# Attention and FFN layer: squares of o to SBUF, a moved look, and one low half on another engine

## The edit

The square of o writes its unused elementwise result to a new SBUF tile in bf16 instead of to o's own PSUM bank, so `freed["o"]` is given by the copy, and the squares have the semaphore `o_squared`, on which the gates wait. ScalarE's look at up0 moves from chunk 1 to the last chunk, behind `high("up1")`. The last chunk's second low half is computed by VectorE, not by GpSimd.

```diff
@@ semaphores and tiles
-        o_copied, r_ready, g_done = sem("o_copied"), sem("r_ready"), sem("g_done")
+        o_squared, r_ready, g_done = sem("o_squared"), sem("r_ready"), sem("g_done")
+        square_junk = ctx.enter_context(nc.sbuf_tensor("square_junk", [P, D], BF16))
@@ o_out, ScalarE
-                copy(o_sb[:, c % 2, :], bank_of["o", c][:]).then_inc(o_copied, 1)
-
-                act.wait_ge(o_copied, c + 1)
-                nc.scalar.activation(bank_of["o", c][:], o_sb[:, c % 2, :], ACT.Square,
-                                     accum_out=ss_o[:, c:c + 1]).then_inc(freed["o"], 1)
+                copy(o_sb[:, c % 2, :], bank_of["o", c][:]).then_inc(freed["o"], 1)
+
+                act.wait_ge(freed["o"], c + 1)
+                if c >= 1:
+                    act.wait_ge(o_squared, c)
+                nc.scalar.activation(square_junk[:], o_sb[:, c % 2, :], ACT.Square,
+                                     accum_out=ss_o[:, c:c + 1]).then_inc(o_squared, 1)
@@ the loop over chunks, ScalarE
-                if c == 1:
-                    look("up0")
...
                 if c == NT - 1:
                     high("up1")
+                    look("up0")
@@ gates, VectorE
-                dve.wait_ge(freed["o"], c + 1)
+                dve.wait_ge(o_squared, c + 1)
@@ the loop over chunks, VectorE
                 p_low(c, 0)
-                if c == 1:
+                if c in (1, NT - 1):
                     p_low(c, 1)
@@ gates, GpSimd
-                pool.wait_ge(freed["o"], c + 1)
+                pool.wait_ge(o_squared, c + 1)
@@ the loop over chunks, GpSimd
-                if c != 1:
+                if c in (0, 2):
                     p_low(c)
```

## The program it belongs to

```python
qkvu = layernorm(x) @ W_qkvu.T;  q, k = silu(q), silu(k)
# per block: decayed scores inside the block, and a decayed state kv from all earlier blocks
o = (q * q_decay) @ kv + ((q @ k.T) * diag_decay) @ v
kv = block_decay * kv + (k * k_decay).T @ v
o = o * rsqrt(mean(o * o, axis=-1) + 1e-6)
x = x + (u * o) @ W_out.T
n = layernorm(x)
x = x + ((silu(n @ gate_w.T * gate_s) * (n @ up_w.T * up_s)) @ down_w.T) * down_s
```

## Where the time went without the edit

| | |
|---|---|
| time, median of 3 runs | 200.08 us (199.9 to 202.14) |
| the profiled execution | 200.49 us, span of its slowest core (core 1) 198.7 us |
| spans of the eight cores | 194.7 to 198.7 us |
| PE, DVE, ACT, POOL busy | 177.1, 155.5, 134.4, 49.3 us |
| granted TensorE clock, core 1 | 0.980 |

### Profiler output for the unedited kernel

How to read it: one execution, slowest core, us unless ns; L and a number is a source line. 1 busy time by engine, 2 the same in 40 slices (tenths; PEclk the granted TensorE clock), 3 DMA queues, 4 the chain that set the end, 5 groups by cost and what they waited for, 6 DMA issues and landing times.

```text
span 198.7 us, 3724 instructions; the slowest of 8 cores (194.7 to 198.7 us)
## 1 busy us (share of the span) xinstructions
PE 177.1 (89%) x1352; PEld 117.4 (59%) x1352; DVE 155.5 (78%) x360; ACT 134.4 (68%) x261; POOL 49.3 (25%) x65
## 2 busy tenths in 40 slices
PE   7969898999999779999978999967999869599992
PEld 7953444655444334678774467736989668436551
DVE  2589789978993988797989999999788776892055
ACT  3789898796999474499969568996684696600000
POOL 2024040899003505570678700000000000000000
PEclk9999999999999969999999999999999999969998
DMA  5899805004257686993011045506000000000014
GB/s 107 257 278 332 292 12 211 3 0 160 66 200 165 152 190 150 270 331 95 30 56 53 2 150 223 158 0 214 5 0 3 3 3 0 3 3 3 0 46 168
DMA packets 8582, 21.83 MB, mean 110 GB/s; under 512 B 1008, under 2 KB 4336, under 8 KB 7408
## 3 DMA queue, kind: packets, MB, share of 16 engines
q1 hardware_dynamic: 8416, 21.50, 35.3%
q10 hardware_dynamic: 144, 0.02, 0.1%
HBM read 17.32 MB, written 1.05 MB: 92 GB/s over the span
## 4 chain that ended last, share of the span: by engine, by line
DVE 30%; PE 29%; ACT 19%; issue 8%; POOL 7%; DMA 4%; SPq 1%; POOLq 0%; DVEq 0%; ACTq 0%
PE main L434 9%; PE main L720 5%; DVE kvq_up L1087 4%; DMA raw<-w_k 4%; PE sc_ps L720 4%; DVE kd_region L1337 3%; PE main L564 3%; ACT att_h L737 2%; ACT stacks L737 2%; POOL rms L1469 2%; PE sc_ps L564 2%; ACT kvq_up L754 2%; ACT kvq_up L737 1%; DVE u_sb L1372 1%; DVE att_h L1329 1%
## 5 line engine op out<-in xcount | busy, mean ns | idle before, releaser
L471 PE MATMUL main<-xto_region,kvq_up 128*128 128x512 f16 x84 | 18.4, 379 | 0.0
L564 PE MATMUL main<-pre_v,gate_region 128*128 128x256 f16 x88 | 13.2, 272 | 3.1 <-issue 3.1
L434 PE MATMUL main<-kvq_up,xto_region 128*128 128x512 f16 x48 | 12.7, 422 | 2.2 <-DVE sc_up L1103 2.2
L564 PE MATMUL sc_ps<-pre_v,gate_region 128*128 128x256 f16 x88 | 13.3, 272 | 0.7 <-issue 0.7
L471 PEld LDWEIGHTS main<-xto_region,kvq_up 128*128 128x128 f16 x84 | 8.2, 100 | 9.4
L737 ACT ACTIVATE att_h<-kd_region 128x256 f16<-128x256 f32 x22 | 9.0, 409 | 6.9 <-DVE kd_region L1337 6.6
L720 PE MATMUL main<-stacks,att_h 128*128 128x512 f16 x44 | 11.7, 425 | 2.2 <-DVE att_h L1329 2.2
L1388 POOL TENSOR_TENSOR tmp<-kd_region,tmp 128x512 f16<-128x512 f32 x7 | 9.4, 1355 | 17.0 <-ACT tmp L737 8.9
L1087 DVE SCALAR_TENSOR_TENSOR kvq_up<-raw,w_scale,kvq_up 128x2048 f16<-128x2048 f32 (+2 forms) x7 | 12.0, 1728 | 1.7 <-ACT kvq_up L737 1.7
L564 PE MATMUL main<-pre_v,kvq_up 128*128 128x256 f16 x88 | 13.2, 273 | 0.0
L564 PE MATMUL sc_ps<-pre_v,kvq_up 128*128 128x256 f16 x88 | 13.2, 273 | 0.0
(11 more groups left out here) (228 smaller groups left out, 455.5 us busy)
## 6 DMA issues: line engine op xcount, KB each, us to landing
raw<-w_gate SPq DMA_DIRECT2D x2, 1024.0 KB, 6.7
raw<-w_up SPq DMA_DIRECT2D x2, 1024.0 KB, 8.3
stacks<-tmp SPq DMA_DIRECT2D x12, 128.0 KB, 2.4
stacks<-gate_region SPq DMA_DIRECT2D x12, 128.0 KB, 2.3
xa<-x_pre SPq DMA_DIRECT2D x2, 512.0 KB, 7.8
raw<-w_v SPq DMA_DIRECT2D x2, 512.0 KB, 10.6
xb<-x_own SPq DMA_DIRECT2D x1, 1024.0 KB, 14.5
raw<-w_q SPq DMA_DIRECT2D x1, 1024.0 KB, 16.8
```

The costliest lines, as they stand in the source:

```text
L434: last = nc.tensor.matmul(ps[:], a[s][:, c, tile(t)], weight(m, w, c), start=(n == 0 and c == 0 and w == 0), stop=(n == len(passes) - 1 an ...
L471: last = nc.tensor.matmul(ps[:], weight(m, s, c)[:, g * P:(g + 1) * P], a[w][:, c, :], start=(c == 0 and n == 0), stop=(c == DC - 1 and n ...
L564: last = nc.tensor.matmul(ps[:, i * HALF:(i + 1) * HALF], weight(m, w, c)[:, cc * P:(cc + 1) * P], x2t[part][:, cc, tok], start=(part == 0 ...
```

## Timing with the edit

Run time went up by 1.0%.

The kernel takes 202.78 us (median of 19 runs, 200.54 to 206.02) against 200.96 us for the kernel before in the same comparison: ratio 1.0100, 95% interval 1.0069 to 1.0131. It was forecast at 198.7 us, within 197.4 to 200.2, and became slower by about 2 us. (Runs that something disturbed are left out of the ratios.)

What follows compares the result with a forecast made beforehand. No engine was taken as full from about 92 to 119 us; the end passes between ScalarE, GpSimd and VectorE. Gains of 1.1 + 0.6 = 1.7 us to the layer norm, taken as 1.4, gave 198.7 us, range 197.4 to 200.2.

Steps and rivals of the forecast that it cites:

- GpSimd's low half of chunk 2 begin about 1.2 us earlier: Chunk 2: GpSimd, idle 1.76 us there and freed from its state decay only at 98.4 us, could start 1.2 us earlier.
- nothing is left of the 1.24 us that TensorE waited for the square: At the bank of o: with the bank free at the copy, TensorE's 1.24 us wait vanishes.
- the gating slowed beside GpSimd's piece: Last chunk: gating took 2.53 us beside GpSimd's 2.12 us piece, 0.75 elsewhere; moving the piece gives 1.8 us back.
- The 1.1 us for the earlier chunk: Up front: earlier GpSimd low half and freed bank together bring chunk 2 and chunk 3's weighing forward about 1.1 us.
- The net gain of 0.6 us from the last low half: Last chunk: VectorE's extra low half costs 1.2 us, faster gating returns 1.8 us, net about 0.6 us.
- the moved look fits into ScalarE's idle time of the last chunk: Last chunk: ScalarE's 2.35 us idle time holds the moved look of about 1.05 us, so it costs nothing.
- 1.7 early: Path to the layer norm: 1.1 us from the front plus 0.6 us from the last chunk, 1.7 us gained.
- a lead is carried on behind the layer norm: Behind the layer norm: VectorE, busy 14.19 of 15 us, carries a lead on; TensorE's lead is only 1.1 us; 1.4 taken.
- a smaller loss: Later, where TensorE is nearly full at granted clock 0.96, a denser stretch may lower the clock; no size given.

## Review

### Why the prediction was wrong

It was forecast that the kernel becomes 1.4 us faster; it became about 2 us slower (ratio 1.0100, 1.0069 to 1.0131).

**The main cause is the first part, o's bank freed at the copy, together with the moved look.** With the first part alone undone, the look and the low half as changed, the kernel runs at 0.9970 (0.9941 to 1.0000) of the kernel before; with the look alone put back at 1.0017 (0.9974 to 1.0060); with the first part alone made at 1.0078 (1.0035 to 1.0120). Two things happen.

- *Two subtractions meet.* The prediction let GpSimd's low half of chunk 2 begin about 1.2 us earlier, and it did (its wait is 0.44 us, not 1.76). It did not look at what VectorE does at that time: its own low half of the same chunk began 0.03 us later and took 3.18 us, where it took 1.23 us in the kernel before. Both the early bank and the moved look are needed for this. With the look back in chunk 1, or with GpSimd made to wait for VectorE, the distance from the start of chunk 0's copy of o to the layer norm fell from 25.74 us to 24.3 and 24.5 us. That one wait of GpSimd alone took the ratio from 1.0100 to 1.0031 (0.9998 to 1.0064), which is the larger part of the slowdown. Without the early bank VectorE begins 0.42 us before GpSimd and takes 1.21 us.
- *TensorE's wait was moved, not removed.* The prediction said that nothing is left of the 1.24 us that TensorE waited for the square. What TensorE waits for next is VectorE's gating of chunk 1, which the early bank hardly brings forward. With the first part alone, waits of 1.24 us (for the square) and 0.19 us (before the transposes of chunk 1) became 0.48 and 1.53 us; in the changed kernel, where VectorE is late as well, the second is 1.88 us. Behind the wait of 1.53 us the granted clock fell to 1.2 GHz on three of eight cores with the first part alone and on five with the first part and the low half; between 98 and 112 us it fell on none in the kernels that leave the square as it was. When 1 us of the wait was filled with matmuls whose result nobody uses (in the kernel with the look back in chunk 1), the falls went from five cores to none. A fall that comes there cost 0.8 us at the layer norm and 1.7 us at TensorE's second look, in the FFN. Of the four falls in the changed kernel three came between 100 and 106 us, behind TensorE's wait for VectorE's drawn-out low half, and did not put off the layer norm; the fourth came near 107 us, behind the wait of 1.88 us, and cost core 7 0.45 us up to the layer norm.

The Trainium skill, in "SBUF — State Buffer", section "SBUF: two separate sides", says that GpSimd and VectorE share a pair of ports as an exclusive lock, that a VectorE instruction with two SBUF inputs takes part in it against a GpSimd instruction that reads SBUF, and that whichever starts first keeps it for the whole instruction. The traces agree: GpSimd first, VectorE's piece takes 3.18 us and ends 1.1 us after GpSimd's 2.13 us; VectorE first, GpSimd's takes 2.79 us. The prediction reckoned with the gating slowed beside GpSimd's piece where that goes away, in the last chunk, and overlooked the same where it comes about.

**The steps one by one.** The 1.1 us for the earlier chunk failed: in the changed kernel VectorE's gating of chunk 1 comes 1.3 us later after chunk 0's copy than before, 16.08 against 14.77 us (core 1 of both). Even so, with the first two parts alone the layer norm comes 0.5 us earlier than before (25.05 against 25.55 us), since the late gating of chunk 2 misses GpSimd's piece. The net gain of 0.6 us from the last low half was right in its mechanism beside the kernel before, and too small: made alone, this part shortens the way to the layer norm by 0.94 us, with 1.22 us paid and the gating at 0.75 us, not 2.53. Beside the other two parts it failed: with the low half on GpSimd again the gating takes 0.75 us as well, so nothing comes back for the 1.22 us, and the way is 25.74 us with this part and 25.05 without it. So the layer norm is 0.2 us late instead of 1.7 early. That the moved look fits into ScalarE's idle time of the last chunk held. Even with the two subtractions kept apart, the layer norm comes 1.0 to 1.3 us earlier than before, not 1.7.

**That a lead is carried on behind the layer norm** failed as well. The low half alone brings 0.94 us to the layer norm and ends at 0.9994. One part of the loss is a load: ScalarE waits up to 2.1 us for the weight piece up2 on four cores, as on one before. Another goes with the clock: in every variant its mean is lower (0.976 to 0.981) than before (0.984), and in the 29 runs of the kernel before, a core at a granted clock of 0.98 spans 197.3 us on average and one at 0.99 195.7. The prediction named this as a smaller loss and gave it no number. In the changed kernel the layer norm is 0.2 us late and TensorE's second look 0.7 us; the remaining 1.3 us of the 2 us come behind it. Its cores span 198.37, 197.75 and 196.33 us at granted clocks of 0.97, 0.98 and 0.99, those of the kernel before, in the 29 runs, 198.20, 197.27 and 195.67: at equal clock 0.2 to 0.7 us more, the size of that delay. But 50 of its 88 core spans stand at 0.97 or lower, of the kernel before 24 of 232. This says where the rest lies; that the clock is its cause is not shown by an experiment.

**What stays open.** With the first part alone nothing collides, the layer norm comes 0.33 us earlier and TensorE's second look as before, and the kernel is 0.8% slower all the same; with the last low half added it is at 1.0017, though its clock fell on more cores in this stage (five, not three). So the price of the moved wait in the whole time is not resolved. Nor is the length of a wait all that decides on a fall: TensorE's wait of 1.24 us in the kernel before was followed by none, the one of 1.27 us in the changed kernel by falls, and the one of 1.88 us by a fall on one of five cores. Why the clock falls more often in the FFN, also in kernels that are alike there but for an earlier start, is not settled either. In the profiled executions it fell between 154 and 163 us on five cores before the change and on all eight after it and with the low half alone; behind the second look it fell on two cores before, four after, five with the low half alone and seven with everything but the first part. Filling the waits in the FFN with matmuls added new waits. One execution per kernel is also few for such counts; only the means of the clock rest on many runs.

### What to carry to other kernels

A wait of an engine that runs ahead is not a gain by being removed: follow the engine to what it waits for next, and add up the wait there. Here waits of TensorE of 1.24 and 0.19 us became 0.48 and 1.53 us, and its clock fell behind the longer one. A gain read from the kernel before, as that of the last low half, holds only while the two instructions still lie side by side after the other parts of the change. When an instruction of GpSimd is brought forward, look at which VectorE instruction with SBUF inputs it will lie beside, and which of the two begins first; here an order forced by one semaphore was worth 1.2 us at the layer norm and 0.7% of the time.

### What the runs showed of the hardware

- Behind a wait of TensorE of 1.53 us its clock fell to 1.2 GHz on one, three, three and five of eight cores that run the same program at the same distance, in four kernels; with 0.65 us left of the wait it fell on none. Waits of 0.19 to 1.24 us in the same stage were followed by no fall, one of 1.27 us was, on two cores of the changed kernel. The Trainium skill, in "TensorE: Matmul & The Clock Gate", section "What's actually happening", says that activity of TensorE is what releases the throttle; the filled wait agrees with this, as it held the clock at 1.00.
- The same VectorE subtraction of 128x1024 took 1.21 us alone and 3.18 to 3.19 us when GpSimd's had begun 0.03 us earlier; GpSimd's, which began first, took 2.13 us.
- Useless products ahead of TensorE's branches did not fill the waits there: on core 0 one of 0.42 us became 2.28 us, and one of 2.22 us became 1.46 us with 2.05 us of products behind it. The profile gives these waits as issue. The cause was not looked for.
